# A transformer block over 32 masked sequences: the order of the residual's load, and where the weights are loaded and split

### Which function is being tuned?

```python
# x: (32, 256, 256) f32, adj: (32, 256, 256) bool, 8 heads of 32, d_ff 1024
nx = _layernorm(x, ln1_g, ln1_b)
q, k, v = (heads of nx @ Wq + bq, nx @ Wk + bk, nx @ Wv + bv)
scores = einsum('bqhd,bkhd->bhqk', q, k) / sqrt(32)
scores = where(adj[:, None], scores, -1e9)
attn = softmax(scores)
x = x + (attn @ v) @ Wo + bo
nx = _layernorm(x, ln2_g, ln2_b)
return x + gelu(nx @ W1 + b1) @ W2 + b2
```

### Which lines change?

The second half of the residual is loaded before the second `fill_stack` of a turn and not behind it. The columns of gains, betas and biases and four of the weights are loaded through ScalarE's queue, the others through SyncE's. ScalarE makes all high parts of the weights; VectorE makes the low parts of Wq, Wk and Wv, GpSimd those of W1, Wo and W2, the last in four quarters in the second turn. Eight of the first turn's first 16 stack transfers are issued by ScalarE. The bias products of Wo and W1 change their order, and each weight has its own semaphores. The raw weights lie in other buffers (W2 in half of the residual's buffer and in that of the hidden layer).

```diff
+        def load_weight(engine, name, w):
+            engine.dma_start(raw[name], w.rearrange("(c p) n -> p c n", p=P)).then_inc(w_in[name], 16)
+
+        def stack_head(engine, c, g, r):
+
+            parts = (slice(0, 3, 2), slice(0, 4, 3), slice(1, 3, 1), slice(1, 4, 2))[r]
+            engine.dma_start(stack[HD * r:HD * r + HD, :, 4 * c + g].bitcast(F32),
+                             proj[HD * g:HD * g + HD, c, parts].bitcast(F32)).then_inc(stacked[2 * c + g // 2], 16)
@@ SyncE
-            sp.dma_start(cols[:], columns).then_inc(consts_in, 16)
-            sp.dma_start(bo_all[:], bo_row.partition_broadcast(P)).then_inc(consts_in, 16)
-            sp.dma_start(b2_all[:], b2_row.partition_broadcast(P)).then_inc(consts_in, 16)
-            for name, w in (("wq", wq), ("wk", wk), ("wv", wv), ("wo", wo), ("w1", w1), ("w2", w2)):
-                sp.dma_start(raw[name], w.rearrange("(c p) n -> p c n", p=P)).then_inc(w_in[name], 16)
+            load_weight(sp, "wk", wk)
             sp.dma_start(adj_u8[:], adj_dram[:, 0:TILES]).then_inc(adj_in, 16)
+            sp.dma_start(bo_all[:], bo_row.partition_broadcast(P)).then_inc(rows_in, 16)
+            sp.dma_start(b2_all[:], b2_row.partition_broadcast(P)).then_inc(rows_in, 16)
+            for half in range(2):
+                sp.dma_start(raw_w2[half], w2.rearrange("(c p) n -> p c n", p=P)[:, FC // 2 * half:FC // 2 * (half + 1)]
+                             ).then_inc(w_in["w2"], 16)
...
+                if j == 2:
+                    sp.wait_ge(w_lo_ready["w2"], 2)
                 wait(sp, stored[b], 16 * (j - 2))
                 sp.dma_start(x_mid[:, (j - 1) % 2, QT * b:QT * b + QT], x_dram[:, bass.ds((j - 1) * TILES + QT * b, QT)]
                              ).then_inc(x_mid_in[b], 16)
...
                 for g in range(4):
+                    if j == 0 and c == 0 and g >= 2:
+                        continue
+                    for r in range(4):
+                        stack_head(sp, c, g, r)
...
                 if plan.has(j, 3):
                     store(j, 1)
+                if plan.has(j, 1):
+                    load_x_mid(j, 1)
                 if plan.has(j, 0):
                     fill_stack(j, 1)
-                if plan.has(j, 1):
-                    load_x_mid(j, 1)
@@ TensorE
-                if j == 0:
-                    pe.wait_ge(weights_split, 3)
+                if j == 1:
+                    pe.wait_ge(b1_ready, 1)
...
                 if j == 0:
-                    beta_products(pt_bank[0], ("w1",), BE2)
                     pe.wait_ge(w_in["wo"], 16)
                     pe.wait_ge(bv_spread, 1)
                     for k in range(KC):
                         last = pe.matmul(pt_bank[1][:, 0:H], bv_wide[:, k, :], raw["wo"][:, k, :],
                                          start=(k == 0), stop=(k == KC - 1))
-                    last.then_inc(bias_mm, 1)
+                    last.then_inc(bo_mm, 1)
+                    beta_product(dense[2], "w1", 0, BE2, b1_mm)
@@ ScalarE
-            act.wait_ge(w_in["wo"], 16)
-            nc.scalar.copy(split["wo"][0][:], raw["wo"]).then_inc(hi_by_act, 1)
+            act.dma_start(cols[:], columns).then_inc(cols_in, 16)
+            for name, w in (("wq", wq), ("wv", wv), ("wo", wo), ("w1", w1)):
+                load_weight(act, name, w)
+
+            def round_weight(name):
...
+                for k in range(KC):
+                    nc.scalar.activation(split[name][0][:, k, :], raw[name][:, k, :], ACT.Identity,
+                                         scale=cols[:, gain[name] + k:gain[name] + k + 1]
+                                         ).then_inc(w_hi_ready[name], 1)
+
+            act.wait_ge(cols_in, 16)
+            round_weight("wq")
+            round_weight("wk")
...
+                    if j == 0 and t == 12:
+                        round_weight("wv")
+
+                        wait_read(act, j, "QK0")
+                        wait_read(act, j, "QK1")
+                        for g in (2, 3):
+                            for r in range(4):
+                                stack_head(act, 0, g, r)
...
                 if now:
                     split_proj(j, 3)
+                if j == 0:
+                    round_weight("w1")
+                    round_weight("wo")
+                    round_weight("w2")
@@ GpSimd
+            def split_w1():
+                hi, lo = split["w1"]
+                pool.wait_ge(cols_in, 16)
+                pool.wait_ge(w_in["w1"], 16)
+                for k in range(KC):
+                    nc.gpsimd.tensor_scalar(gained_w1[:, k, :], raw["w1"][:, k, :],
+                                            cols[:, gain["w1"] + k:gain["w1"] + k + 1], 1.0, ALU.mult,
+                                            ALU.mult).then_inc(w1_gained, 1)
+                for k in range(KC):
+                    pool.wait_ge(w1_gained, k + 1)
+                    pool.wait_ge(w_hi_ready["w1"], k + 1)
+                    nc.gpsimd.tensor_tensor(lo[:, k, :], gained_w1[:, k, :], hi[:, k, :].bitcast(F32),
+                                            ALU.subtract).then_inc(w_lo_ready["w1"], 1)
+
+            def split_w2(quarter):
+                hi, lo = split["w2"]
+                chunks = slice(2 * quarter, 2 * quarter + 2)
+                pool.wait_ge(w_hi_ready["w2"], quarter // 2 + 1)
+                nc.gpsimd.tensor_tensor(lo[:, chunks], raw_w2[quarter // 2][:, 2 * (quarter % 2):2 * (quarter % 2) + 2],
+                                        hi[:, chunks].bitcast(F32), ALU.subtract).then_inc(w_lo_ready["w2"], 1)
...
+                    if j == 1 and t in (2, 5, 8, 11):
+                        split_w2((t - 2) // 3)
...
                 if j == 0:
-                    pool.wait_ge(weights_split, 4)
-                    for number, name in enumerate(("wo", "w2")):
-                        pool.wait_ge(hi_by_act, number + 1)
-                        nc.gpsimd.tensor_tensor(split[name][1][:], raw[name], split[name][0][:].bitcast(F32),
-                                                ALU.subtract).then_inc(weights_split, 1)
+                    split_w1()
+                    pool.wait_ge(w_hi_ready["wo"], 1)
+                    nc.gpsimd.tensor_tensor(split["wo"][1][:], raw["wo"], split["wo"][0][:].bitcast(F32),
+                                            ALU.subtract).then_inc(w_lo_ready["wo"], 1)
```

More of the change, by code:

```diff
@@ L160, in gnn_block, with chunks_in @@
         rstd2 = sb("rstd2", [P, TILES])
+        def chunks_in(place, count):
+            return place.rearrange("p a b -> p (a b)").rearrange("p (c n) -> p c n", c=count)
         raw = {
[L164 to L169, removed]
-        }
-        bv_wide = hidden[:, 2, 0:KC * P].rearrange("p (k m) -> p k m", k=KC)
-        G1, BE1, G2, BE2, BQ, BK, BV, B1 = 0, 2, 4, 6, 8, 10, 12, 14
+            "wq": chunks_in(probs[:, 2], KC), "wk": chunks_in(probs[:, 3], KC), "wv": chunks_in(probs[:, 1], KC),
+            "wo": hidden[:, 2].rearrange("p (c n) -> p c n", c=KC), "w1": chunks_in(probs_t[:, 4:8], KC),
+        }
+        raw_w2 = [x_mid[:, 1], chunks_in(hidden[:, 0:2], FC // 2)]
+        gained_w1 = chunks_in(probs_t[:, 0:4], KC)
+        bv_wide = sb("bv_wide", [P, KC, P])
+        gain = {"wq": 0, "wk": 0, "wv": 0, "w1": 4}
+        BE1, BE2, BQ, BK, BV, B1 = 2, 6, 8, 10, 12, 14
         score_bank = [psum(f"score_bank{i}") for i in range(2)]
@@ L177, in gnn_block @@
         dense = [psum(f"dense{i}") for i in range(DENSE_BANKS)]
-        consts_in = sem("consts_in")
+        cols_in, rows_in = sem("cols_in"), sem("rows_in")
         w_in = {name: sem(f"{name}_in") for name in split}
         ident_ready, half_ready = sem("ident_ready"), sem("half_ready")
-        bias_mm, biases_ready, bv_ready, bv_spread = (
-            sem("bias_mm"), sem("biases_ready"), sem("bv_ready"), sem("bv_spread"))
-        hi_by_dve, hi_by_act, weights_split = sem("hi_by_dve"), sem("hi_by_act"), sem("weights_split")
+        qk_mm, bv_mm, bo_mm, b1_mm = sem("qk_mm"), sem("bv_mm"), sem("bo_mm"), sem("b1_mm")
+        qk_bias_ready, bv_ready, bv_spread, bo_ready, b1_ready = (
+            sem("qk_bias_ready"), sem("bv_ready"), sem("bv_spread"), sem("bo_ready"), sem("b1_ready"))
+        w_hi_ready = {name: sem(f"{name}_hi_ready") for name in split}
+        w_lo_ready = {name: sem(f"{name}_lo_ready") for name in split}
+        w1_gained = sem("w1_gained")
         x_ln1_in, adj_in = sem("x_ln1_in"), sem("adj_in")
@@ L297, in _, with beta_product @@
         def _(pe):
[L298 to L306, removed]
-                last.then_inc(bias_mm, 1)
-            pe.wait_ge(consts_in, 16 * 3)
-            beta_products(pv_bank, ("wq", "wk"), BE1)
+            def beta_product(bank, name, column, beta, done):
+                pe.wait_ge(w_in[name], 16)
+                for m in range(split[name][0].shape[2] // P):
+                    for k in range(KC):
```

(96 more changed lines are left out.)

### Where does the old version spend its time?

The page is one execution under the profiler, slowest core; times in us unless marked ns, Lnnn a source line. Parts: engine busy times, 40 slices in busy tenths (PEclk is TensorE's granted clock), DMA queues, the critical chain, the costliest instruction groups (busy, mean ns, idle before and its releaser), DMA issues.

```text
span 951.0 us, 19355 instructions
## 1 busy us (share of the span) xinstructions
PE 862.7 (91%) x6332; PEld 745.6 (78%) x6332; DVE 668.7 (70%) x2213; ACT 582.9 (61%) x1568; POOL 505.7 (53%) x777
## 2 busy tenths in 40 slices
PE   4774798999899899989999899999999899999988
PEld 4653668888798888879888888878888797888877
DVE  3673668687776868777686777868686786768643
ACT  1462666666576767667666666666676566667611
POOL 1433655565555647554565556556564545646532
PEclk9798899999999999999999899999999899999999
DMA  5737162553717253451816246281615428062100
GB/s 193 162 77 174 34 144 51 129 122 85 166 45 177 52 146 83 118 132 51 200 35 148 69 104 147 58 193 47 163 45 141 108 58 194 14 160 51 45 23 23
DMA packets 78195, 99.07 MB, mean 104 GB/s; under 512 B 18192, under 2 KB 45072, under 8 KB 78096
## 3 DMA queue, kind: packets, MB, share of 16 engines
q1 hardware_dynamic: 78096, 97.83, 42.0%
HBM read 22.29 MB, written 8.39 MB: 32 GB/s over the span
## 4 chain that ended last, share of the span: by engine, by line
PE 54%; SPq 24%; DMA 6%; ACT 5%; issue 4%; DVE 4%; POOL 3%; DVEq 0%; ACTq 0%
SPq L268 23%; PE dense L316 16%; PE dense L380 16%; PE pt_bank L348 10%; DMA x_mid<-in_x 5%; PE score_bank L333 5%; PE pv_bank L365 4%; ACT probs L510 2%; POOL x_mid L839 2%; PE dense L391 2%; POOL probs L834 2%; PE dense L400 1%; DVE proj L683 1%; ACT L565 1%; DMA probs<-in_wq 1%
## 5 line engine op out<-in xcount | busy, mean ns | idle before, releaser
L834 POOL TENSOR_SCALAR probs<-probs,row_inv 128x256 f32<-128x256 f32 x512 | 246.1, 496 | 218.7 <-DVE row_inv L650 214.2
L510 ACT ACTIVATE probs<-probs,neg_max 128x256 f32<-128x256 f32 x512 | 256.0, 504 | 39.2 <-DVE neg_max L644 38.7
L644 DVE CUSTOM_DVE_ANT_0 probs<-score_bank,mask_add 128x256 f32<-128x256 f32 x512 | 195.3, 418 | 60.5 <-PE score_bank L333 59.9
L348 PE MATMUL pt_bank<-ident,probs 128*128 128x128 f32 x1024 | 162.5, 283 | 49.5 <-POOL probs L834 49.2
L520 ACT COPY probs_t<-pt_bank 128x512 f32<-128x512 f32 x160 | 94.0, 587 | 139.0 <-PE pt_bank L348 138.7
L348 PEld LDWEIGHTS pt_bank<-ident,probs 128*128 128x128 f32 x1024 | 124.3, 145 | 68.9 <-POOL probs L834 52.8
L880 POOL TENSOR_TENSOR hid_lo<-hidden,hid_hi 128x512 fp32r<-128x512 f32 x80 | 107.3, 1349 | 108.1 <-DVE hid_hi L723 108.1
L380 PE MATMUL dense<-w_hi,hid_hi 128*128 128x256 f32 x512 | 153.5, 300 | 3.6 <-DVE x_mid L694 2.8
L380 PE MATMUL dense<-w_hi,hid_lo 128*128 128x256 f32 x512 | 143.5, 280 | 0.0
L380 PE MATMUL dense<-w_lo,hid_hi 128*128 128x256 f32 x512 | 143.5, 280 | 0.0
L723 DVE CAST hid_hi<-hidden 128x512 fp32r<-128x512 f32 x128 | 85.3, 676 | 72.8 <-ACT hidden L565 72.3
(11 more groups left out here) (93 smaller groups left out, 1696.8 us busy)
## 6 DMA issues: line engine op xcount, KB each, us to landing
stack<-proj SPq DMA_DIRECT2D x512, 128.0 KB, 2.5
norm<-in_x SPq DMA_DIRECT2D x16, 512.0 KB, 3.9
x_mid<-in_x SPq DMA_DIRECT2D x32, 256.0 KB, 3.0
out<-x_mid SPq DMA_DIRECT2D x32, 256.0 KB, 2.5
probs_t<-in_w SPq DMA_DIRECT2D x2, 1024.0 KB, 9.8
adj_u<-in_adj SPq DMA_DIRECT2D x16, 128.0 KB, 3.0
probs<-in_wq SPq DMA_DIRECT2D x1, 256.0 KB, 6.3
probs<-in_wk SPq DMA_DIRECT2D x1, 256.0 KB, 6.6
```

The lines of the kernel that those rows point to most:

```text
L348: last = pe.transpose(pt_bank[t % 2][:, S * k + P * q:S * k + P * q + P], probs[:, t % 4, q, P * k:P * k + P], ident[:])
L510: nc.scalar.activation(probs[:, t % 4, q, :], probs[:, t % 4, q, :], ACT.Exp, bias=neg_max[:, t, q:q + 1], scale=-1.0, accum_out=row_sum[: ...
L644: nc.vector.tensor_tensor_reduce(probs[:, t % 4, q, :], score_bank[t % 2][:, S * q:S * q + S], mask_add[:, QT * b + q, :], -SCALE, HUGE, A ...
L834: last = nc.gpsimd.tensor_scalar(probs[:, t % 4, q, :], probs[:, t % 4, q, :], row_inv[:, t, q:q + 1], 1.0, ALU.mult, ALU.mult)
```

### How fast was the old version?

| what | before |
|---|---|
| median of 3 runs | 952.48 us |
| the profiled execution, its span | 952.81 us, 951.0 us |
| busy: TensorE | 862.7 us (91%) |
| busy: VectorE, ScalarE, GpSimd | 668.7, 582.9, 505.7 us |
| mean granted TensorE clock | 0.965 |
| chain of waits: share of SyncE's queue at L268 | 23% |
| chain of waits: share of the load of the residual | 5% |

### What was expected?

From the third group on TensorE was taken to bound the kernel, stopping once a group. 952.5 - 31 - 10 + 3 + 1 gave about 915 us, less 2 us for the clock: 913 us, between 903 and 925.

### Faster or slower?

The kernel now needs 4.2% less time.

The changed kernel takes 912.07 us (median of 4 runs, 911.44 to 913.39), the kernel before 952.77 us beside it (952.01 to 953.11): a ratio of 0.9576, with a 95% interval of 0.9559 to 0.9592. The profiled spans are 951.0 and 909.6 us.

A forecast was written before the change was run, and what follows sets the result against it.

The forecast's parts named there:

- The main cause: Each group's last load, behind 16 stack transfers, delays GpSimd's bias addition and TensorE's transposes by 2.35 us; nearly all goes.
- The limit that comes next: With the load early, the row sum's inverse (474.20 us) limits; probabilities at about 475.15 us, TensorE at its wait at 475.56.
- 31 us back: TensorE's waits between 140 and 900 us, 33.5 us in 14, of which 31 us were expected back.
- 2 us more off for the clock: TensorE's clock, 0.965 in the mean, should dip less after fewer stops: 2 us off, to 913 us.
- The long stop: The 12.0 us wait in the pipeline's first full turn: the stack becomes the limit there, and 10 us are gained.
- The start: Loss of 3 us before the first exponentials, plus 1 us for W2's low part in the second turn.
- The reasons given: At the start, W1's bias product (3.63 us) stands behind Wo's (2.05 us); ScalarE issues eight transfers and makes three more roundings.
- The strongest way to a slower kernel: Load waits for the store, delaying the stack: some 3 us in 16 groups, start 5 us; about 1005 us; slower 0.03.

### Why was the prediction right, and where its sum was not?

**The main cause.** SyncE issues the DMAs of a turn in a fixed order. In the kernel before, the load of the residual's second half stood behind 16 stack transfers; GpSimd waited for it before it scaled the next turn's first probabilities, and TensorE, the engine that bounds the kernel, stopped once a turn, for 1.2 to 3.4 us. With the load ahead of the transfers the stop is gone: between 140 and 900 us TensorE waited 3.3 us for the probabilities, for 33.5 us before. With this order alone, and all the rest as before, the kernel took 912.04 us, the whole change 912.07 us; with all the rest changed and the old order, 950.22 us, not different from before (ratio 0.9994, 0.9963 to 1.0025). The order is the whole gain of 41 us.

**The limit that comes next: right.** The prediction read from the trace that the inverse of the row sums comes just in time once the load is early. GpSimd now idles 0.73 us for it, and of 33.5 us of waits for probabilities 3.3 us are left; 30.2 us of waiting went, and 31 us were forecast.

**What these waits are worth: right in the total, wrong in its parts.** The prediction took a wait for its length and gave the clock 2 us. Stops made with idle work on GpSimd gave the prices. A stop of 1.1 us in each turn cost nothing (912.50 us), because TensorE runs ahead of VectorE and GpSimd behind it and waits there less. Two waits for VectorE, 9.8 us in all or 0.75 us a turn, had appeared with the change, and with the stops of 1.1 us they were gone but for 0.5 us: they are part of that slack. A stop of 2.7 us cost 54.12 - 52.87 = 1.25 us where the clock stayed up. So a stop costs about its length less 1.45 us (an estimate, from 2.7 - 1.25). The kernel before bears it out: its turns at full clock with stops of 2.0, 2.2 and 2.5 us took 53.43, 53.62 and 53.94 us, within 0.02 us of 52.88 us and this price. By that price the stops in eleven turns of the middle (25.8 us in all, in the trace from 166 to 769 us) cost 10.2 us, and the remaining 11.3 us of the 21.5 us gained there are the clock: in six of the eleven turns before, TensorE ran slower for some us after the stop and the turn was 1.5 to 2.8 us longer than this price. The mis-sized terms are thus "31 us back", since only two fifths of a stop's length (10.2 of 25.8 us) was its own cost in these turns, and "2 us more off for the clock", which was 11 us there alone. That the two errors cancelled is luck. That the clock follows the stop, and not the traffic of the late load, is shown: with the load early, stops of 4.3 us in each turn brought the clock to 0.50 for 3.4 us behind them and the kernel to 991.01 us, and stops of 2.7 us made turns of 54.87 us in the mean of the fastest of ten executions, for 54.83 us before (stops of 2.35 us in the mean).

Of the Trainium skill, "TensorE: Matmul & The Clock Gate", section "HAM oscillation — how this bites in real kernels", says that a wait for a DMA in each tile lets TensorE's clock fall, so that every next tile starts cold. The trace of the kernel before agrees in part, since the clock fell behind six of eleven such stops and not behind every one; and the wait need not be one for a DMA: one for GpSimd alone did the same (clock 0.50 behind stops of 4.3 us).

**The long stop: right, and a little low.** The stop of 12.0 us in the second turn was counted as 10 us. From the start to the end of this turn (110.11 us before) the order alone gained 12.1 us (98.02 us); the stack of Q and K took over the limit with waits of 1.5 us there and 1.8 us in the changed kernel, as was said.

**The start: a loss was forecast, and none is shown.** The forecast was 3 us later through the new order of two bias products and ScalarE's roundings and transfers, and 1 us through W2's low part. At first sight it came: SyncE's issue of the third group's input, early in the second turn, is at 56.04 us for 53.50 us before. But with the order of the load alone, and the first turn as before, the same issue was at 56.02 us, since TensorE's clock rose later (0.66 from 42 to 46 us, for 1.00). One turn on, the changed kernel is 1.2 us behind that one (99.24 for 98.02 us, one trace each), and as a whole the two take 912.07 and 912.04 us. So the 4 us did not come. By the end of the second turn the forecast had 10 - 3 - 1 = 6 us gained, and 10.9 us were (110.11 - 99.24); behind it 31 + 2 = 33 us, and 30.5 us were. The total was near because these errors have opposite signs.

The reasons given fail too. The bias products were done at 30.0 us, since VectorE had what they need before the last projections, and TensorE then idled 6.8 us for the first stack transfers. The weights did come sooner (the projections began at 14.73 us for 19.55 us); that was lost in the stack. Its first 16 transfers came from two queues at once, and the first heads' bytes shared the DMA engines with the next ones'. With one queue for them the first scores began at 32.6 us for 36.9 us. In each case that is when the transfer issued at about 29 us landed: after 4.0 us with one queue, after 7.8 us with two. ScalarE did nothing else for 5.7 us while it issued its eight, as was foreseen. The Trainium skill, "DMA: Bandwidth & Descriptors", section "Issuing engines are not separate DMA queues", says that DMAs of several issuing engines run on the same 16 DMA engines and interleave, and save only issue time. The traces agree: with one queue a transfer of 128 KB was issued every 0.64 us, which is 205 GB/s (202 GB/s were measured from 32 to 40 us), and two queues reached 222 GB/s. DMA rows between 22 and 42 us, for the changed kernel and, last, for the one with one queue:

```profile
q1 hardware_dynamic: 1663, 2.74, 64.6%
q10 hardware_dynamic: 640, 1.05, 26.0%
...
stack<-proj SPq DMA_DIRECT2D x24, 128.0 KB, 4.8
stack<-proj ACTq DMA_DIRECT2D x8, 128.0 KB, 4.7
...
stack<-proj SPq DMA_DIRECT2D x26, 128.0 KB, 2.4
```

A transfer took 4.7 to 4.8 us to land in the median with two queues, and 2.4 us with one.

**The strongest way to a slower kernel: did not come.** The prediction feared that the load, which waits for the store just ahead of it, would hold the queue for over 3 us a turn and make the stack late. It does hold the queue (store and load together from 438.45 us to 442.02 us in one turn), and the second 16 transfers start later by that. Their heads are used in the second half of the next turn, and no wait for them shows between 140 and 900 us.

**Open.** Why a stop of the same 2.7 us is followed by a slower clock in five turns and by full clock in six was not tried; the kernel before shows the same, with two stops of 2.5 us of which one was followed by a slower clock. Nor was it settled whether the changed start as a whole gains or loses; it is within 0.4% either way.

### What carries over to other kernels?

In a queue with a fixed order, put the transfer that the next stage's first instruction hangs on ahead of the bulk that is needed later; the place to look is the engine off the critical path that waits for it at the end of a turn. Price a stop of TensorE by what it does behind it: a short one may vanish in slack, and a longer one, where the clock fell, cost 0.9 to 1.5 times its length here. A second queue can delay what the first would have delivered first: here it moved a tenth more bytes in the same time (222 for 202 GB/s), and the first consumer started 4.3 us later.

### What did the runs show of the hardware?

- With a stop of 2.7 us in each turn, five of eleven turns had a lower clock (0.97 or 0.94 over the turn) and six none; with 1.1 us none of eleven, with 4.3 us all of them.
- Stops that are followed by a slower clock in some turns go with scattered times: the kernel with stops of 2.7 us spread over 7.8 us in ten runs (941.72 us at a mean clock of 0.974 to 949.51 us at 0.962) and the kernel before over 10.8 us in thirteen (946.31 us at 0.973 to 957.15 us at 0.960); with stops of 1.1 us it was 2.7 us in four (911.08 to 913.73). The numbers of runs differ, so the spreads compare only roughly.
- The additions of 128x256 f32 on GpSimd took 0.82 us each in the mean with six in a row, and 1.00 us with two.
